# A graph layer's dense pass: x loaded plainly and added by VectorE, two nodes per statistics instruction, small tiles at both ends

**Profile.** How to read it: one execution, slowest core, us unless ns; L and a number is a source line. 1 busy time by engine, 2 the same in 40 slices (tenths; PEclk the granted TensorE clock), 3 DMA queues, 4 the chain that set the end, 5 groups by cost and what they waited for, 6 DMA issues and landing times.

```text
span 1008.0 us, 9706 instructions
## 1 busy us (share of the span) xinstructions
PE 397.6 (39%) x2364; PEld 369.0 (37%) x2364; DVE 761.0 (76%) x2127; ACT 494.7 (49%) x1343; POOL 639.5 (63%) x657
## 2 busy tenths in 40 slices
PE   1998898610668666666667750000000000000000
PEld 0987898600568665565557740000000000000000
DVE  7975967299798888998998853056889999999700
ACT  1331332100444444454554432000199999999998
POOL 4777877447777777777777302677777877773000
PEclk9995555555787777777877755555555555555555
DMA  5977339421133222232322210258789999999413
GB/s 190 352 255 250 117 117 299 128 66 31 42 65 72 63 58 65 65 68 60 73 61 65 53 34 10 72 124 202 166 228 271 264 295 273 275 278 265 155 68 137
DMA packets 90303, 144.35 MB, mean 143 GB/s; under 512 B 64410, under 2 KB 65485, under 8 KB 87968
## 3 DMA queue, kind: packets, MB, share of 16 engines
q0 software_dynamic: 27472, 67.51, 27.9%
q1 hardware_dynamic: 59170, 59.84, 18.4%
q10 hardware_dynamic: 3604, 16.38, 4.9%
HBM read 100.85 MB, written 46.03 MB: 146 GB/s over the span
## 4 chain that ended last, share of the span: by engine, by line
DVE 29%; POOL 27%; PE 19%; issue 11%; ACT 9%; DMA 3%; SPq 0%; ACTq 0%; DVEq 0%; POOLq 0%
POOL xs L608 13%; PE psA L952 6%; POOL home L608 6%; DVE yard L1320 5%; POOL xs L654 5%; PE psG L884 5%; PE psG L963 4%; ACT home L849 4%; ACT xs L849 3%; DVE prod L1164 3%; PE psA L896 3%; DVE elb L1167 3%; DVE yard L1341 2%; DVE st L1328 2%; POOL xs L669 2%
## 5 line engine op out<-in xcount | busy, mean ns | idle before, releaser
L654 POOL DMA_INDIRECT xs<-in_x_dram,srcb x392 | 396.5, 1012 | 135.4 <-issue 124.8
L849 ACT ACTIVATE xs<-xs,arx 128x64 f32<-128x64 f32 x520 | 173.3, 426 | 2.1 <-DVE arx L1441 2.1
L608 POOL DMA_INDIRECT xs<-slot_rows,qidx x130 | 124.4, 957 | 44.3 <-issue 39.3
L952 PE MATMUL psA<-yard,xs 128*65 128x128 f32 x784 | 125.8, 320 | 26.7 <-DVE yard L1320 25.7
L952 PEld LDWEIGHTS psA<-yard,xs 128*65 128x65 f32 x784 | 108.4, 165 | 34.7 <-DVE yard L1320 31.5
L963 PE MATMUL psG<-w,yard 65*128 65x129 f32 x784 | 113.4, 300 | 0.0
L884 PEld LDWEIGHTS psG<-att,xs 128*128 128x128 f32 x480 | 106.3, 324 | 9.8 <-ACT xs L712 9.8
L1320 DVE TENSOR_SCALAR yard<-iota,lrb,wb 128x128 f32<-128x128 f32 x392 | 107.4, 360 | 0.5
L963 PEld LDWEIGHTS psG<-w,yard 65*128 65x128 f32 x784 | 107.3, 216 | 1.0
L884 PE MATMUL psG<-att,xs 128*128 128x2 f32 x480 | 100.2, 331 | 8.6 <-ACT xs L712 8.6
L849 ACT ACTIVATE home<-home,arx 128x64 f32<-128x64 f32 (+1 forms) x264 | 88.0, 426 | 0.9 <-DVE arx L1441 0.9
(11 more groups left out here) (258 smaller groups left out, 776.7 us busy)
## 6 DMA issues: line engine op xcount, KB each, us to landing
xs<-in_x_dram POOLq DMA_DIRECT2D x20, 832.0 KB, 11.1
out_dram<-xs SPq DMA_DIRECT2D x10, 1664.0 KB, 8.8
xs<-in_x_dram ACTq DMA_DIRECT2D x17, 768.0 KB, 4.2
slot_rows<-yard SPq DMA_DIRECT2D x64, 192.0 KB
yard<-in_x_dram SPq DMA_DIRECT2D x12, 800.0 KB, 7.8
home<-in_x_dram POOLq DMA_DIRECT2D x10, 832.0 KB, 12.3
out_dram<-home SPq DMA_DIRECT2D x5, 1664.0 KB, 8.7
xs<-in_x_dram,srcb POOLq DMA_INDIRECT x392, 2.4
```

The source lines that it names most:

```text
L608: gp.indirect_dma_start(to, None, table, bass.IndirectOffsetOnAxis(ap=numbers, axis=0)).then_inc(s, 16)
L654: gp.indirect_dma_start(xs[:, g % RING, 0:D], None, x[:, :], bass.IndirectOffsetOnAxis(ap=srcb[:, g:g + 1], axis=0)).then_inc(s_gs[c % GS] ...
L849: ins = A.activation(wt[i % WR][0:np_, j, :], wt[i % WR][0:np_, j, :], ACT.Identity, bias=fin[i % 2][0:np_, 2, j:j + 1], scale=fin[i % 2][ ...
L952: ins = T.matmul(psA[0:E1, u % 2, j * BK:(j + 1) * BK], xs[:, (k * EP + b0 + j) % RING, :], hotw[u % 4][:, j, :], start=True, stop=True)
```

**Timings so far.**

| what | value |
|---|---|
| time, median of 3 runs | 1010.29 us (1009.33 to 1013.35) |
| the profiled execution's own time | 1009.7 us |
| span of its profile | 1008.0 us |
| busy, whole span: VectorE, GpSimd, ScalarE | 761.0, 639.5, 494.7 us |
| GpSimd, 691.47 to 875.03 us: ten tiles between pairs of accumulating loads | 18.35 us per tile |
| ScalarE, `apply` of one full tile (L849 x52) | 17.23 to 17.33 us |
| last `apply` ends | 1003.25 us |
| VectorE per tile, L1429 to L1433 / L1440 and L1441 | 1.16 / 0.68 us |
| 690 to 1008 us, queue q0 (windows and loads of x) | 44.72 MB, 58.7% of 16 engines |
| 690 to 1008 us, queue q1 (stores) | 25.60 MB, 20.8% of 16 engines |
| busy share of the DMA engines, 750 to 920 us | 0.99 to 1.02 |

**Computes.**

```python
x_t = x @ W2.T                                  # x: 100000 nodes x 64
ar = (x * att_r).sum(-1)
f_srt = concatenate([x[src], edge_attr], -1) @ W1.T     # 50000 edges, sorted by dst
e = leaky_relu(ar[dst] + (f_srt * att_l).sum(-1), 0.01)
alpha = softmax of e over the edges of one dst
h = segment_sum(x_t[src] * alpha[:, None], dst, N)
out = layernorm(h + bias) * ln_gamma + ln_beta  # per node, over 64 features
result = layernorm(x + out)                     # per node, no scale or shift
```

**Patch.** The tiles of the dense pass have sizes 20, 32, thirteen times 52, 28 and 24, with the small 40-partition tile put in as the fourth. SyncE loads x into three buffers in `home` (the first three tiles' as soon as the edge phase is through with `home`), and VectorE adds it to the tile. The gathered tiles have five buffers, all in `xs`. One `bn_stats` takes two nodes interleaved, so that its even and odd halves are the two nodes and no operation joins halves. For the first four tiles each step follows the one before at once; later the factors of a tile come after the selection of the next, and ScalarE takes the next tile's root halfway through an `apply`.

```diff
+    SIZES = (20, 32) + (TN,) * 13 + (28, 24)
+    TL = [(P, sum(SIZES[:i]), n) for i, n in enumerate(SIZES)]
+    TL.insert(3, (XP, TW, 4))
+    NT, AHEAD = len(TL), 4
...
-        WR, WX, WS = 8, 5, 4
+        WR, WS = 5, 4
...
+        xt = [home[:, b * TN * D:(b + 1) * TN * D].rearrange("p (n f) -> p n f", f=D) for b in range(3)]
...
+            def x_rows(i):
+                sp.dma_start(part(xt[i % 3], i), node_rows(x, i)).then_inc(s_x[i % 3], 16)
+
+            sp.wait_ge(s_er, 1)
+            for i in range(3):
+                x_rows(i)
...
-            for i in range(TILES + 1):
+            for i in range(NT):
+                if i + 3 < NT:
+                    sp.wait_ge(s_sel, i + 1)
+                    x_rows(i + 3)
                 sp.wait_ge(s_y, i + 1)
                 if i >= WS:
                     sp.wait_ge(s_st[i % WS], 16 * (i // WS))
-                sp.dma_start(tile_rows(out, i), part(wt[i % WR], i)).then_inc(s_st[i % WS], 16)
+                sp.dma_start(node_rows(out, i), part(wt[i % WR], i)).then_inc(s_st[i % WS], 16)
...
-            def add_nodes(i):
-                pool.wait_ge(s_sel, i + 1)
-                for c in halves_of(i):
-                    gp.dma_start(part(wt[i % WR], i)[:, c, :], tile_rows(x, i)[:, c, :], accum_op=ALU.add
-                                 ).then_inc(s_x[i % 3], 16)
...
-                if i:
-                    add_nodes(i - 1)
-            add_nodes(TILES)
...
+            for i in range(AHEAD):
                 root(i)
-                if i:
-                    apply(i - 1)
-            apply(TILES)
+                apply(i, 0, TL[i][2])
+            root(AHEAD)
+            for i in range(AHEAD, NT):
+                half = TL[i][2] // 2
+                apply(i, 0, half)
+                if i + 1 < NT:
+                    root(i + 1)
+                apply(i, half, TL[i][2])
...
-                V.copy_predicated(w, along(pnone(i)[0:np_, 0:nj]), over(crow[0:np_, :], nj)).then_inc(s_sel, 1)
+                step(V.copy_predicated(w, along(pnone(off, nj)[0:np_]), over(crow[0:np_, :], nj)))
+                dve.wait_ge(s_x[i % 3], 16 * (i // 3 + 1))
+                done(V.tensor_tensor(w, w, part(xt[i % 3], i), ALU.add), s_sel, i + 1)
...
-                for j in range(nj):
-                    ins = V.bn_stats(b6[:, j, :], y[:, j, :])
-                step(ins)
...
+                for q in range(nj // 2):
+                    ins = V.bn_stats(bn[i % BN][0:np_, q, :], y[:, 2 * q:2 * q + 2, :].rearrange("p n f -> p f n"))
+                ins.then_inc(s_bn, 1)
...
-            for i in range(TILES + 4):
-                if i <= TILES:
-                    selected(i)
-                if 0 <= i - 2 <= TILES:
-                    moments(i - 2)
-                if 0 <= i - 3 <= TILES:
-                    factors(i - 3)
+            for i in range(NT):
+                selected(i)
+                if i > AHEAD:
+                    factors(i - 1)
+                moments(i)
+                if i < AHEAD:
+                    factors(i)
+            factors(NT - 1)
```

More of the change, by code:

```diff
@@ L38, in gnn_resnorm, with windows_of @@
     QUADS = TW // 4 + 1
+    SIZES = (20, 32) + (TN,) * 13 + (28, 24)
+    assert sum(SIZES) == TW
+    TL = [(P, sum(SIZES[:i]), n) for i, n in enumerate(SIZES)]
+    TL.insert(3, (XP, TW, 4))
+    NT, AHEAD = len(TL), 4
+    def windows_of(b, n):
+        return sum(16 * (TL[i][2] // 4) for i in range(b, n, 3))
     XN, XTILES = 25, 12
@@ L172, in gnn_resnorm @@
         assert 3 * NW <= AW
-        WR, WX, WS = 8, 5, 4
-        wt = [(flat if b < WX else home)[:, b % WX * TN * D:(b % WX + 1) * TN * D].rearrange("p (n f) -> p n f", f=D)
-              for b in range(WR)]
+        WR, WS = 5, 4
+        wt = [flat[:, b * TN * D:(b + 1) * TN * D].rearrange("p (n f) -> p n f", f=D) for b in range(WR)]
+        xt = [home[:, b * TN * D:(b + 1) * TN * D].rearrange("p (n f) -> p n f", f=D) for b in range(3)]
         yard = sb("yard", [P, 3 * XN * D])
@@ L204, in gnn_resnorm, with by_node @@
         qmask = sb("qmask", [P, 9 * QUADS], i16)
-        bn = [prod[:, :, :].rearrange("p n f -> p (n f)")[:, b * TN * 6:(b + 1) * TN * 6].rearrange(
-            "p (n w) -> p n w", w=6) for b in range(2)]
+        BN = 3
+        bn = [prod[:, :, :].rearrange("p n f -> p (n f)")[:, b * TN * 3:(b + 1) * TN * 3].rearrange(
+            "p (q w) -> p q w", w=6) for b in range(BN)]
+        def by_node(i, np_, nj):
+            return bn[i % BN][0:np_, 0:nj // 2, :].rearrange("p q (h w) -> p (q h) w", h=2)
         fin = [arx[:, b * 7 * TN:(b + 1) * 7 * TN].rearrange("p (k n) -> p k n", n=TN) for b in range(2)]
@@ L230, in gnn_resnorm, with two_of, one_of, pnone @@
         HT = 8
[L232 to L240, removed]
+        def two_of(off, nq):
+            return psT[:, 0, off // 2:off // 2 + 2 * nq].bitcast(i32).rearrange("p (q j) -> p q j", j=2)
+        def one_of(off, nq):
+            a = 3 * (off % (HT * TN)) // 4
+            return psG[1][:, off // (HT * TN), a:a + 3 * nq].bitcast(i32).rearrange("p (q j) -> p q j", j=3)
+        def pnone(off, nj):
+            return psA[:, off // (9 * TN), off % (9 * TN):off % (9 * TN) + nj].bitcast(i32)
         rooms = flat[:, 0:5 * CH].rearrange("p (k n) -> p k n", n=CH)
@@ L407, in tile_rows, with node_rows @@
             return t[0:P * TW, :].rearrange("(p n) f -> p n f", p=P)[:, i * TN:(i + 1) * TN, :]
+        def node_rows(t, i):
+            np_, off, nj = TL[i]
+            if off == TW:
+                return tile_rows(t, TILES)
+            return t[0:P * TW, :].rearrange("(p n) f -> p n f", p=P)[:, off:off + nj, :]
         def part(t, i):
-            return t[0:XP, 0:4, :] if i == TILES else t[:, :, :]
-        def halves_of(i):
-            return cut(TN, 26) if i < TILES else cut(4, 4)
+            return t[0:TL[i][0], 0:TL[i][2], :]
         def x_for_tensor(eng, t):
@@ L562, in _ @@
                     sp.wait_ge(s_st[i % WS], 16 * (i // WS))
-                sp.dma_start(tile_rows(out, i), part(wt[i % WR], i)).then_inc(s_st[i % WS], 16)
+                sp.dma_start(node_rows(out, i), part(wt[i % WR], i)).then_inc(s_st[i % WS], 16)
             for b in range(WS):
-                sp.wait_ge(s_st[b], 16 * len(range(b, TILES + 1, WS)))
+                sp.wait_ge(s_st[b], 16 * len(range(b, NT, WS)))
         @block.gpsimd
@@ L664, in _ @@
                     window(halo[:, k, h, :], slots[:, :], hidx[:, k, h:h + 1], s_hg)
-            def add_nodes(i):
-                pool.wait_ge(s_sel, i + 1)
-                for c in halves_of(i):
-                    gp.dma_start(part(wt[i % WR], i)[:, c, :], tile_rows(x, i)[:, c, :], accum_op=ALU.add
-                                 ).then_inc(s_x[i % 3], 16)
             pool.wait_ge(s_fw, 32)
             pool.wait_ge(s_quad, 1)
-            for i in range(TILES + 1):
+            for i in range(NT):
+                np_, off, nj = TL[i]
                 if i >= WR:
                     pool.wait_ge(s_st[(i - WR) % WS], 16 * ((i - WR) // WS + 1))
-                for q in range(QN) if i < TILES else range(1):
-                    np_ = P if i < TILES else XP
+                if i >= 3:
+                    pool.wait_ge(s_sel, i - 2)
+                for q in range(nj // 4):
+                    c = off // 4 + q
                     window(wt[i % WR][0:np_, 4 * q:4 * q + 4, :].rearrange("p n f -> p (n f)"), slots[:, :],
-                           qidx[0:np_, i * QN + q:i * QN + q + 1], s_win[i % 3])
-                if i:
-                    add_nodes(i - 1)
-            add_nodes(TILES)
+                           qidx[0:np_, c:c + 1], s_win[i % 3])
             for b in range(3):
-                pool.wait_ge(s_x[b], sum(16 * len(halves_of(i)) for i in range(b, TILES + 1, 3)))
+                pool.wait_ge(s_win[b], windows_of(b, NT))
         @block.scalar
@@ L834, in _, with apply @@
             A.copy(psA[:, 1, 0:6 * TN + 4].bitcast(i32), none[:, 9 * TN:4 * QUADS]).then_inc(s_qm, 1)
-            def rows_of(i):
-                np_, nj = (P, TN) if i < TILES else (XP, 4)
-                return np_, nj
             def root(i):
-                np_, nj = rows_of(i)
+                np_, off, nj = TL[i]
                 act.wait_ge(s_bn, i + 1)
-                deviation(fin[i % 2][0:np_, 0, 0:nj], fin[i % 2][0:np_, 0, 0:nj], eps[0:np_, :]).then_inc(s_sd, 1)
-            def apply(i):
-                np_, nj = rows_of(i)
+                deviation(fin[i % 2][0:np_, 0, 0:nj], by_node(i, np_, nj)[:, :, 2], eps[0:np_, :]).then_inc(s_sd, 1)
+            def apply(i, j0, j1):
+                np_, off, nj = TL[i]
                 act.wait_ge(s_rb, i + 1)
-                for j in range(nj):
+                for j in range(j0, j1):
                     ins = A.activation(wt[i % WR][0:np_, j, :], wt[i % WR][0:np_, j, :], ACT.Identity,
                                        bias=fin[i % 2][0:np_, 2, j:j + 1], scale=fin[i % 2][0:np_, 1, j:j + 1])
```

(43 more changed lines are left out.)

**Outcome.** The kernel now needs 2.6% less time.

| | before | after |
|---|---|---|
| time, median | 1010.29 us | 984.83 us (983.13 to 988.56, 5 runs) |
| ratio to before, 95% interval | | 0.974 (0.9713 to 0.9767) |
| profiled execution: its own time / its span | 1009.7 / 1008.0 us | 988.56 / 986.6 us |
| first window issued | 640.86 us | 641.80 us |
| last window issued | 913.90 us | 925.45 us |

The change made the kernel 25 us faster, half of the 50 us that were forecast.

The account below looks back on a forecast made before the run. VectorE, at 18.3 us per tile, was to bound the dense pass: free near 697, 13 full tiles to 936, then 15 us of applications and 6 of store to 957, plus 1.7 us: 959; predicted 960 us, range 948 to 988.

Parts of the forecast that it names:

- that lag: Dense pass of the kernel before: ScalarE starts late, behind three tiles of lag; no separate size given.
- ScalarE left alone at the end: Dense pass of the kernel before: ScalarE, needing 17.3 us per 52 applications, is left alone at the end.
- The first step that failed: Dense pass, GpSimd: without the loads of x its tile falls from 18.35 to 16.3 us, below VectorE's 18.3.
- The second: Dense pass, small fourth tile: VectorE is free near 697 us, before 13 full tiles of 18.3 us.
- The early start of the first tile: Start of the dense pass: tile 0 needs only five windows, so VectorE begins near 649 us instead of 658.88.
- The end: After 936 us: applications of the last 28 and 24 nodes, about 15 us, and store with end, about 6 us.
- VectorE's tile: Dense pass: selections, addition, statistics and factors sum to 18.3 us per full tile, more than ScalarE and GpSimd need.
- the addition: VectorE adding x, 3,328 elements per tile at 0.95 to 1.04 ns each: 3.6 us.
- the statistics: VectorE, 26 instructions per tile over 128 elements, 195 ns each: 5.1 us.
- The queues' 15.4 us per tile: DMA queues in the dense pass, at 240 and 388 GB/s while busy: about 15.4 us per tile, below VectorE's.
- The rival named in the prediction: VectorE's statistics at half rate, 8.5 us, plus 1.5 us window waits: tile 23.3 us, time 1024 us; chance of slower 0.04.

**Why the prediction was right in its direction and forecast twice the gain.**

The kernel became 25 us faster, 984.83 us (ratio 0.974), where 960 us were predicted. The gain comes mainly from the shorter lag behind the windows (GpSimd's indirect DMAs, which gather the table rows of a tile); the forecast had named that lag, and ScalarE left alone at the end, as costs of the kernel before. Its sum had no term for two limits that kept the gain at half, and the measured time falls into the stated 948 to 988 us only because the range reached far enough, so that much is luck. The two limits: VectorE's additions hold up the issue of windows, and VectorE stands for a root that ScalarE has queued behind other work.

**What made it faster.** GpSimd issues its last window no earlier than before (925 us against 914), but ScalarE has less left when the windows end: VectorE's factors now follow the next tile's selection, where before they ran three tiles behind. From 930 us on ScalarE has 156 nodes to apply, where before it had 212 from 932 us on. That is 56 nodes at 0.333 us, 18.6 us of the 20.8 us by which the last application moved. ScalarE's first and last rows of this stretch, first in the kernel before, then in the kernel after:

```profile
932.27 17.33 ACT L849 ACTIVATE xs<-xs,arx 128x64 f32<-128x64 f32 x52 [0.30 <-DVE arx L1441]
...
984.61 18.64 ACT L849 ACTIVATE home<-home,arx 128x64 f32<-128x64 f32 x56
```

```profile
929.98 8.72 ACT L868 ACTIVATE xs<-xs,arx 128x64 f32<-128x64 f32 x26 [2.26 <-DVE arx L1459]
...
969.78 12.68 ACT L868 ACTIVATE xs<-xs,arx 128x64 f32<-128x64 f32 x38
```

In the kernel before, one tile less of lag alone gave 1001.07 us, ratio 0.9885, and VectorE then waited 22 us for loads of x, which GpSimd issues behind the windows of the next tile; in the kernel after, where SyncE loads x ahead, it waits for none. The DMA engines also had less to do: they were busy 0.75 of the time from 750 to 920 us, before 1.01. How the remaining gain divides between the plain loads and the last tiles of lag was not tried.

The two-node statistics are needed as well. Adding x on VectorE costs 3.63 us per tile, and the statistics with the joins of halves that fall away give 2.7 of them back (6.67 + 1.16 us before, 5.17 after). With the statistics put back to one node per instruction, and all else of the change kept, VectorE's tile grew from 18.25 to 20.87 us and the kernel took 1017.35 us, ratio 1.0041 to the kernel before: the gain was gone.

**The first step that failed: with the loads of x taken off GpSimd its tile was to become 16.3 us, so that VectorE alone would bound the pass.** The subtraction was right for the loads, but the addition that replaces them holds up GpSimd. In nearly every full tile one window issue begins during it and takes up to 4.2 us in place of 0.95, so that 13 windows take 19.2 to 19.5 us, above VectorE's 18.25. With the second operand of the addition in PSUM (a row there in place of x's values), at the same length, the mean window issue fell from 1149 to 945 ns, 39.9 us over the pass. That is more than the loads of x had cost GpSimd, about 29 us (273.0 us from its first window to its last in the kernel before, less 195 steps of 1.25 us).

**The second: with the small fourth tile VectorE was to be free near 697 us.** It was through with that tile's statistics at 699, but then stood until 714.8 for a root that ScalarE had queued behind 52 applications. The forecast counted engine times and left out the order of ScalarE's queue. Yet this gap did not cost its 15.6 us: when only the three tiles before it go without lag, so that VectorE selects the next tile meanwhile, the gap shrank to 2.8 us and the kernel took 983.17 us (ratio 0.9709), because VectorE then waited for windows instead. With the operand in PSUM alone it took 985.67 us (ratio 0.9731), because the gap remained. With both it took 972.75 us (ratio 0.9607). From the first window to the end, closing the gap alone took 3.7 us off, the operand in PSUM alone 2.8 us, both together 14.1 us: two limits lay close to each other, and each fills the time that removing the other frees. So about half of the missing 25 us is theirs jointly.

**The early start of the first tile, forecast near 649 us, gained nothing in the whole.** It came at 649.64, but with fifteen even tiles and lag from the start the kernel took 986.21 us, the same. VectorE then waited 14.4 us for windows between 700 and 935 us: while window issues pace the pass, an early start of the engines behind them is mostly spent waiting.

**The end, forecast as about 15 us of applications and 6 us of store, was too short.** VectorE's last statistics ended at 959.4 us and the span at 986.6, 27.2 us later. ScalarE was one full tile behind, so its end is 156 nodes in one piece from 929.98 us on, not the last 52. With both limits removed the kernel still took 972.75 us and not 960, and there two things make up the 13.9 us by which its span of 970.9 us exceeds the forecast 957: VectorE's last statistics ended at 943.8 us instead of 936, after waits of 3.25 and 4.94 us for roots queued on ScalarE, and the end took 27.1 us instead of 21.

**What held.** VectorE's tile (18.3 us forecast, 18.25 measured; the terms as written add up to 18.2), the addition (3.6 and 3.63) and the statistics (5.1 and 5.17) came out as estimated from rows of the same operations. The queues' 15.4 us per tile is 15.9 by the prediction's own rates (1.70 MB at 240 and 3.41 MB at 388 GB/s), still below VectorE's tile. The rival named in the prediction, statistics at half rate because they read words 64 apart, did not happen.

**What to carry to other kernels.**

When work is moved from a queue to an engine, price what the moved instruction does to its neighbours and not only its own length: here an addition with two operands in SBUF cost GpSimd 39.9 us, more than the about 29 us of loads that the change had taken from it. When a visible gap is closed and the time does not move, look for the wait that takes its place before calling the gap harmless, and test the two limits together, since each alone can show almost nothing. An early start and small first tiles are worth little to an engine that does not set the pace. Count the order of an in-order queue with the work on it: the root of four nodes took 0.28 us, and VectorE stood 15.56 us for it.

**What the runs showed of the hardware.**

An indirect DMA issue on GpSimd took 0.95 us beside copies with a mask in PSUM, beside the statistics, and beside an addition with one operand in PSUM; it took 3.3 to 4.2 us when it began in an addition of 3.6 us with both operands in SBUF, and ended 0.8 us after that (in the kernel after and with three tiles without lag). A `bn_stats` over 128 elements with a stride of 64 words took 5.17 / 26 = 0.199 us, against 6.67 / 52 = 0.128 us for 64 elements that lie together: 1.55 times the time for twice the elements. The 64 further elements take 1.1 ns each, as much as an element of the addition (3.63 us for 3,328), so no cost of the stride is to be seen.
